# A two-layer graph kernel: bias products of the first group placed elsewhere, carrier products removed, and the second softmax's turns and products regrouped

**Profiler page.** One profiled execution on the slowest core, in us unless ns is written; L12 is line 12 of the kernel. 1 busy time (PEld: TensorE's weight loads), 2 busy tenths in 40 slices (PEclk: granted clock), 3 DMA queues, 4 the chain that ended last, 5 costly groups with the idle time before them and its releaser, 6 DMA issues.

```text
span 1780.3 us, 47520 instructions
## 1 busy us (share of the span) xinstructions
PE 1731.7 (97%) x18873; PEld 1015.2 (57%) x18873; DVE 1180.8 (66%) x3383; ACT 818.6 (46%) x1489; POOL 729.1 (41%) x992
## 2 busy tenths in 40 slices
PE   6789999999999999999999999999999999999989
PEld 3554655656565565655656465565656556565554
DVE  6876766767666675766767676675766767576651
ACT  4544445444454444445444454544445444444531
POOL 3234434444343443434343444443434353443422
PEclk9879999999999999999999999999999999999989
DMA  5210110001111000111100111000111100111000
GB/s 176 79 41 20 31 30 27 25 11 35 26 31 30 27 15 21 31 30 31 27 8 32 25 31 30 27 19 17 35 26 31 29 27 10 25 31 28 6 14 18
DMA packets 70798, 54.05 MB, mean 30 GB/s; under 512 B 47419, under 2 KB 70549, under 8 KB 70549
## 3 DMA queue, kind: packets, MB, share of 16 engines
q1 hardware_dynamic: 70548, 50.60, 10.3%
HBM read 25.01 MB, written 12.58 MB: 21 GB/s over the span
## 4 chain that ended last, share of the span: by engine, by line
PE 92%; DVE 3%; POOL 2%; issue 1%; ACT 1%; DMA 0%; POOLq 0%; SPq 0%; DVEq 0%; ACTq 0%
PE psum L1302 52%; PE psum L1368 19%; PE psum L1616 5%; PE psum L1479 3%; PE psum L1605 2%; PE psum L1384 2%; PE psum L1506 2%; PE psum L1490 1%; PE psum L1310 1%; PE psum L1658 1%; PE psum L1631 1%; POOL x L570 1%; PE psum L1577 1%; PE psum L1649 1%; PE psum L1339 1%
## 5 line engine op out<-in xcount | busy, mean ns | idle before, releaser
L516 POOL TENSOR_TENSOR hT_lo<-space_g,hT_hi 128x512 f16<-128x512 f32 x192 | 221.9, 1156 | 358.4 <-DVE hT_hi L851 358.4
L1302 PE MATMUL psum<-space_n,w_hi 128*128 128x512 f16 x1152 | 345.2, 381 | 2.3 <-DVE space_n L946 1.6
L650 ACT ACTIVATE space_g<-psum,vecs 128x512 f32<-128x512 f32 x192 | 131.9, 687 | 274.2 <-PE psum L1302 273.9
L508 POOL TENSOR_TENSOR rstd<-ve,minus_half 128x1 f32<-128x1 f32 (+1 forms) x192 | 116.3, 606 | 332.8 <-DVE neg_mean L928 330.4
L1368 PE MATMUL psum<-w_hi,hT_hi 128*128 128x384 f16 x768 | 251.0, 327 | 0.0
L1368 PE MATMUL psum<-w_hi,hT_lo 128*128 128x384 f16 x768 | 250.3, 326 | 0.0
L1368 PE MATMUL psum<-w_lo,hT_hi 128*128 128x384 f16 x768 | 250.3, 326 | 0.0
L1302 PE MATMUL psum<-space_n,w_lo 128*128 128x512 f16 x576 | 219.3, 381 | 0.0
L851 DVE CAST hT_hi<-space_g 128x512 f16<-128x512 f32 x192 | 83.0, 432 | 172.5 <-ACT space_g L650 172.5
L1302 PEld LDWEIGHTS psum<-space_n,w_hi 128*128 128x128 f16 x1152 | 107.5, 98 | 129.3 <-issue 6.8
L1302 PE MATMUL psum<-w_v_hi,space_t_hi 128*128 128x384 f16 (+1 forms) x384 | 127.1, 331 | 2.6 <-DVE space_t_lo L946 2.1
(11 more groups left out here) (257 smaller groups left out, 3989.9 us busy)
## 6 DMA issues: line engine op xcount, KB each, us to landing
vB<-space_v SPq DMA_DIRECT2D x256, 49.5 KB, 2.2
xin<-x_dram SPq DMA_DIRECT2D x16, 768.0 KB, 4.9
out_dram<-resid SPq DMA_DIRECT2D x64, 192.0 KB, 1.9
hT_hi<-L_ffn_W_dram SPq DMA_DIRECT2D x4, 576.0 KB, 4.0
adj_in<-adj_dram SPq DMA_DIRECT2D x16, 128.0 KB, 4.7
hT_lo<-L_ffn_W_dram SPq DMA_DIRECT2D x3, 576.0 KB, 4.6
hT_hi<-L_gnn_Wv_dram SPq DMA_DIRECT2D x1, 576.0 KB, 5.8
hT_hi<-L_gnn_Wk_dram SPq DMA_DIRECT2D x1, 576.0 KB, 6.9
```

Source lines behind the costliest of these rows:

```text
L508: steps.done(pl.tensor_tensor(rstd[:, t, :], ve[:, t, :], minus_half[:, 0:n], ALU.pow))
L516: pl.tensor_tensor(hT[1][:, m, :], gel[m % 2][:, :], hT[0][:, m, :], ALU.subtract)\
L650: act.activation(gel[m % 2], bank(6 + m % 2), ACT.Gelu, bias=bf1[:, m:m + 1])\
L1302: last = pe.matmul(o, lhs(k, a), rhs(k, b), start=(n == 0), stop=(n == total_ - 1))
```

**Timings so far.**

| | before |
|---|---|
| time, median of 3 | 1781.99 us (1781.6 to 1785.94) |
| profiled execution | 1782.09 us, span 1780.3 us |
| TensorE busy | 1731.7 us (97%) |
| VectorE, ScalarE, GpSimd busy | 66%, 46%, 41% |
| chain that ended last | TensorE 92%, VectorE 3%, GpSimd 2% |
| 36.5 to 125 us (most of group 0), TensorE busy | 69.5 of 88.5 us |
| granted TensorE clock, 36.5 to 59, 59 to 92, 92 to 125 us | 0.81, 0.86, 0.75 |
| 151 to 257 us (one group), TensorE busy | 105.8 of 106 us, granted clock 1.00 |

**Computes.**

```python
x = x + gnn(layernorm(x), adj)        # masked attention over the 64 nodes of a graph, 12 heads
normed = ln(x) * g1 + b1
scores = sigmoid(normed @ Wr + br)
idx = top_k(-scores, 10)              # the ten lowest-scored nodes of a graph
attn_out = softmax(q(normed) k(normed)^T / sqrt(32)) v(normed) @ Wo + bo    # used at idx only
w = scores / (sum(scores) + 1e-6)
pooled = einsum('bl,bld->bd', w, normed)
mix_out = (normed + scores[..., None] * pooled[:, None, :]) @ Wm + bm
h = x + where(mask(idx), attn_out, mix_out)
out = h + gelu(ln(h) @ W1 + bf1) @ W2 + bf2
```

**Modification.**

- The bias products run in another order (`BIASES`) and at other places of group 0, each over 32 or 128 equal columns instead of one, and VectorE's sums and rests of the weights move with them; the order of some rests, of ScalarE's high parts and of the loads of a few rows changes.
- The carriers go. The waits that they stood behind are now taken before one of the last products of the work ahead (`ahead_of`, `ahead_of_last`).
- The second softmax's probabilities are no longer padded: two graphs side by side (120 by 128) are turned at once, four turns instead of eight. A graph's context product then uses the 64 rows of its nodes, so two graphs stand in two row groups and write two PSUM banks.
- GpSimd's clearing of the padded buffer goes; ScalarE's copy and VectorE's rest of the turned probabilities are one instruction each instead of two.

Cut to its core:

```diff
-        p2z = space_g[0:SROWS, :, :].rearrange("p a (b k) -> p (a b) k", k=P)
-        p2T = [space_n[:, GB * NODES + h * GB * SROWS // 2:GB * NODES + (h + 1) * GB * SROWS // 2].bitcast(F16)
-               .rearrange("p (b r) -> p b r", r=SROWS) for h in range(2)]
+        p2T = [space_n[:, GB * NODES + h * TILES * SROWS // 2:GB * NODES + (h + 1) * TILES * SROWS // 2].bitcast(F16)
+               .rearrange("p (t r) -> p t r", r=SROWS) for h in range(2)]
...
-            return psum[HD * i:HD * i + HD, CX_BANK:CX_BANK + KC, 0:GB * HQ * TOPK].rearrange(
-                "p c (b k) -> p c b k", k=HQ * TOPK)[:, :, :, TOPK * i:TOPK * i + TOPK]
+            return psum[HD * i:HD * i + HD, CX_BANK:CX_BANK + 2, 0:KC * TILES * HQ * TOPK].rearrange(
+                "p b (c k) -> p c b k", k=HQ * TOPK)[:, :, :, TOPK * i:TOPK * i + TOPK]
...
-        LOWS = {"vector": [*range(FFN_2), FFN_2 + 1, FFN_2 + 2], "pool": [FFN_2, FFN_2 + 3]}
+        LOWS = {"vector": [GNN_V, GNN_K, GNN_Q, FFN_V, FFN_M, FFN_K, FFN_Q, FFN_O, *range(FFN_1, FFN_2), FFN_2 + 1,
+                           FFN_2 + 2], "pool": [FFN_2, FFN_2 + 3]}
+        BIASES = [FFN_V, FFN_K, FFN_Q, FFN_M, FFN_O, *range(FFN_1, FFN_2)]
...
+        def bias_columns(n, m):
+
+            start, width = {FFN_V: (0, 32), FFN_K: (128, 32), FFN_Q: (224, 32)}.get(n, (0, P))
+            return start + m * width, width
...
+                    load_rows()
                     load_w(FFN_1 + 2)
                     load_w(FFN_1 + 3)
-                    load_rows()
...
-                pl.wait_ge(s["z_set"], count(g, 1, 1))
-                rest(1)
-                pl.memset(space_g[0:SROWS, :, :], 0.0).then_inc(s["p2z_clear"], 1)
...
-                half_bank = GB // 2 * SROWS
-                for i in range(2):
-                    act.copy(p2T[0].rearrange("p (h b) r -> p h (b r)", h=2)[:, i, :], bank(PT2_BANK + i, width=half_bank))\
-                       .then_inc(s["p2T_hi"], 1)
+                turned2 = bank(PT2_BANK, width=TILES * SROWS).rearrange("p (t r) -> p t r", r=SROWS)
+                act.copy(p2T[0], turned2).then_inc(s["p2T_hi"], 1)
...
-                    high(2 * KC)
+                    high(3 * KC)
...
-                    if c == KC - 1 and FFN_O <= n < FFN_1:
+                    if c == KC - 1 and n in (FFN_K, FFN_Q):
...
-                if first:
-                    bias_sums(FFN_V)
...
-                if first:
-                    bias_sums(FFN_M)
...
+                if first:
+                    bias_sums(FFN_V)
...
-                    bias_sums(FFN_1)
-                also(1)
+                    bias_sums(FFN_M)
+                    bias_sums(FFN_O)
...
-                also(2)
...
-                also(2)
                 dve.wait_ge(s["p2_exp"], count(g, 1, 1))
                 steps.done(dve.tensor_reduce(den2[:, :], p2, AX_X, ALU.add))
                 steps.settle()
                 steps.done(dve.reciprocal(rden2[:, :], den2[:, :]))
                 steps.settle()
-                dve.wait_ge(s["p2z_clear"], count(g, 1, 1))
-                for b in range(2):
-                    o = NODES * b
-                    last = dve.tensor_tensor(
-                        p2z.rearrange("p (t b) k -> p t b k", b=2)[:, :, b, o:o + NODES],
-                        p2.rearrange("p (t b) n -> p t b n", b=2)[:, :, b, :],
-                        rden2[:, :].rearrange("p (t b) -> p t b", b=2)[:, :, b].unsqueeze(2)
-                        .to_broadcast([SROWS, TILES, NODES]), ALU.mult)
-                last.then_inc(s["p2_set"], 1)
+                dve.tensor_tensor(p2, p2, rden2[:, :].unsqueeze(2).to_broadcast([SROWS, GB, NODES]), ALU.mult)\
+                   .then_inc(s["p2_set"], 1)
...
-                also(2)
-                half_bank = GB // 2 * SROWS
-                for i in range(2):
-                    dve.wait_ge(s["p2T_hi"], count(g, 2, i + 1))
-                    p2v = [p2T[h].rearrange("p (h b) r -> p h (b r)", h=2)[:, i, :] for h in range(2)]
-                    last = dve.tensor_tensor(p2v[1], bank(PT2_BANK + i, width=half_bank), p2v[0], ALU.subtract)
-                last.then_inc(s["p2T_lo"], 1)
+                if first:
+                    bias_sums(FFN_1 + 1)
+                also(1)
+                dve.wait_ge(s["p2T_hi"], count(g, 1, 1))
+                turned2 = bank(PT2_BANK, width=TILES * SROWS).rearrange("p (t r) -> p t r", r=SROWS)
+                dve.tensor_tensor(p2T[1], turned2, p2T[0], ALU.subtract).then_inc(s["p2T_lo"], 1)
                 if more:
                     y_stats(g + 1, 3)
                 if first:
                     bias_sums(FFN_1 + 2)
+                also(2)
...
-                if first:
-                    bias_sums(FFN_1 + 3)
-                also(3)
                 mix_part(2)
                 mix_part(3)
+                if first:
+                    bias_sums(FFN_1 + 3)
+                also(KC)
...
-                    lows(2 * KC)
+                    lows(4 * KC)
...
-            def product(o, lhs, rhs, terms, before_term=None):
+            def product(o, lhs, rhs, terms, ahead_of={}):
 
                 n, total_ = 0, 3 * len(terms)
                 for k in terms:
-                    if before_term is not None:
-                        before_term(k)
                     for a, b in ((0, 0), (0, 1), (1, 0)):
+                        if n in ahead_of:
+                            ahead_of[n]()
                         last = pe.matmul(o, lhs(k, a), rhs(k, b), start=(n == 0), stop=(n == total_ - 1))
                         n += 1
                 return last
...
                     by = b2 if n >= FFN_1 else b1
                     for m in range(KC):
                         for c in range(KC):
-                            last = pe.matmul(ps[:, m:m + 1], W[:, c, m * P:(m + 1) * P], by[:, c:c + 1],
-                                             start=(c == 0), stop=(c == KC - 1))
+                            o, width = bias_columns(n, m)
+                            last = pe.matmul(ps[:, o:o + width], W[:, c, m * P:(m + 1) * P],
+                                             by[:, c:c + 1].to_broadcast([P, width]), start=(c == 0), stop=(c == KC - 1))
...
-            def feed2(f, t, part):
+            def feed2(f, t, part, ahead_of_last=None):
...
+                        if ahead_of_last is not None and n == (part + 1) * PART * 3 - 1:
+                            ahead_of_last()
...
-            def turn_pair(src, t, o, ready, g, signal):
-
-                pe.wait_ge(ready, count(g, TILES, t + 2))
-                if not isinstance(g, int):
-                    pe.matmul(psum[:, o[0], 0:2], ident_h[:, :], ident_h[:, 0:2], start=True, stop=True)
+            def turn_pair(src, t, o, signal):
...
+            def front_ready(g):
+
+                pe.wait_ge(s["y_ready"], count(g, TILES, TILES))
+                if not (isinstance(g, int) and g == 0):
+                    pe.wait_ge(s["mix_read"], count(g - 1, TILES, 3))
+
+            def front_turns():
 
                 for t in range(0, TILES, 2):
-                    if t == 2 and not (isinstance(g, int) and g == 0):
-                        pe.wait_ge(s["mix_read"], count(g - 1, TILES, 3))
-                    turn_pair(y, t, T1_BANKS[t // 2], s["y_ready"], g, s["t1_ps"])
+                    turn_pair(y, t, T1_BANKS[t // 2], s["t1_ps"])
...
-                    if t < 2:
-                        also(FFN_V + t)
-                also(FFN_O)
+                    if t < 3:
+                        also(BIASES[t])
...
-                also(FFN_K)
+                also(FFN_M)
...
-                also(FFN_Q)
...
-                also(FFN_1)
+                also(FFN_O)
...
-                also(FFN_1 + 1)
...
+                also(FFN_1)
...
+                also(FFN_1 + 1)
+
+                def p2_ready():
+                    pe.wait_ge(s["YT_set"], count(g, 1, 1))
+                    pe.wait_ge(s["p2_set"], count(g, 1, 1))
+
+                fill(FILL[10], p2_ready)
+                for t in range(TILES):
+                    pair = p2[:, 2 * t:2 * t + 2, :].rearrange("p b n -> p (b n)")
+                    last = pe.transpose(psum[:, PT2_BANK, t * SROWS:(t + 1) * SROWS], pair,
+                                        const[0:SROWS, C_ID:C_ID + SROWS])
+                last.then_inc(s["pt2_ps"], 1)
                 also(FFN_1 + 2)
...
                 for t in range(TILES):
                     for c in range(KC):
-                        o = psum[:, CX_BANK + c, 2 * t * HQ * TOPK:2 * (t + 1) * HQ * TOPK]
+                        col = (c * TILES + t) * HQ * TOPK
                         for n, (i, j) in enumerate(((0, 0), (0, 1), (1, 0))):
-                            last = pe.matmul(o, v2[i][:, t, c * P:(c + 1) * P],
-                                             p2T[j][:, 2 * t:2 * t + 2, c * HQ * TOPK:(c + 1) * HQ * TOPK],
-                                             start=(n == 0), stop=(n == 2))
```

(160 more changed lines are left out.)

**Predicted.** TensorE was taken to bound the kernel, busy 97% of the span with 92% of the chain. Savings of 6.6 + 1.4 + 4.5 + 12 - 4 = 20.5 us gave about 1761 us, range 1749 to 1774.

**Effect.** The edit cost 2.8% of the run time.

The changed kernel takes 1834.46 us (median of 4, 1832.46 to 1835.63) where the kernel before takes 1782.55 us: ratio 1.0282, 95% interval 1.0269 to 1.0295, 52 us slower. The profiled execution took 1832.46 us, its span is 1830.7 us.

What follows compares the result with a forecast made beforehand.

Steps and rivals of the forecast that it cites:

- only what TensorE itself no longer does counts: Groups 1 to 15: TensorE's queue hardly idles, so only work removed from TensorE itself was to save time.
- its slower case: Context products at 40 ns each cost 25 us more, late loads hold group 1 for 10 us; ends near 1796 us.
- late loads: End of group 0: last two W2 loads wait for VectorE's splits, ScalarE starts group 1 late; about 4 us lost.
- Turning the second softmax half as often: Every group: eight turning products become four, saving half of 0.82 us, 6.6 us over 16 groups.
- Context products: Every group: 36 products of 80 columns become 72 of 40, 1.29 us to 1.2 us, 1.4 us less in all.
- The carriers: The 56 carriers go, counted at 80 ns each although their mean is 172 ns: 4.5 us saved.
- 12 us of gain: Group 0: bias products move to where TensorE waits, and splits leave the second softmax's chain and the mix; about 12 us.

**Why the prediction was wrong.**

The forecast was 1761 us (range 1749 to 1774), and the kernel took 1834.46 us. The cause of the loss is one deleted line. With the buffer that GpSimd cleared, its wait for `z_set` went too, the signal that VectorE has finished the ranking behind `diag`. So GpSimd's four adds on `x1` ran beside VectorE's four writes of `diag` (an identity times the scores, which TensorE spreads over the partitions). A write took 826 ns instead of 250, and TensorE waited 1.9 us for them in every group. With that wait alone put back the kernel took 1777.59 us, 57 us less; with only those adds moved ahead in the kernel before, 1828.73 us, 45 us more.

Step by step:

- In the full groups "only what TensorE itself no longer does counts", because its queue hardly idles. This is the step that failed. A full queue says how much time TensorE spends waiting, not how close its next operand comes. In group 1 of the kernel before, `diag` was done at 198.95 + 0.74 = 199.69 us, and its product started at 200.19: half a microsecond of room. The writes grew by 3.12 - 0.74 = 2.4 us, and 2.4 - 0.5 gives the wait of 1.9 us. The forecast gave GpSimd's clearing and its wait no term, so it did not ask what that wait had kept apart. Neither its slower case (context products at 40 ns, late loads) nor its sum had this. The terms of that slower case add up to 1794 us, not 1796.
- The clock added to it. In nine of 13 groups the 6.3 us behind the wait ran at a granted clock of 0.73, and 18 products took 5.42 instead of 3.88 us in the one looked at; those groups last 109.3 to 109.7 us, the others 107.6 to 108.0, and 105.6 with the wait for `z_set` back, where the clock stays at 1.00.
- Turning the second softmax half as often: 0.41 us a group expected and seen (0.82 to 0.41). Context products (72 of half the size instead of 36): 0.09 us a group expected; they fell from 1.29 to 1.00 us and the next product rose from 1.46 to 1.57, so 0.18. The Trainium skill, TensorEngine Tiling (Array Packing), Key Properties, says that a change of the tiling mode drains the engine; the 0.11 us behind these products, which use 64 rows, agrees with it.
- The carriers, the two-column products ahead of two turns: 4.5 us expected, nothing found on balance. Before, the products of `keys`, the first turn, the second carrier and the second turn took 7.79 + 0.52 + 0.11 + 0.52 = 8.94 us (the first carrier has 0.00 in the chain). With the carriers gone it is 7.58 + 0.52 + 0.32 + 0.52 = 8.94 us: the one product that now stands between the turns takes 0.32 us, which uses up the 0.11. At the turn of `y` the time up to the first part behind it is 2.70 us before and 2.71 with the `z_set` wait back, because the scatter products wait there for VectorE's rest of the turned `y`. The 172 ns that a carrier had on average in the list of instructions were not its price on the chain.
- Group 0: 12 us of gain expected and 4 us of loss by late loads. The late loads were real: moving six of VectorE's splits ahead, with the wait back, won 3.6 us. The gain was not: in that kernel (1773.97 us) the scores of group 1 begin at 150.53 us against 151.02 before. The bias products on the chain sum to 17.6 us before (2.13 + 1.28 + 4.08 + 2.33 + 1.90 + 1.90 + 2.10 + 1.92) and to 18.9 us there (2.13 + 0.70 + 3.98 + 3.98 + 4.05 + 2.01 + 2.01): they moved, but two of them now stand between the scores at 3.98 us, where the first of that shape takes 2.13, in a stretch (36.5 to 59 us) whose granted clock is 0.62 instead of 0.81. Before, the clock read 0.50 from 40.2 to 46.4 us and 0.96 from there to 52 us; now it reads 0.50 while both of these run (42.4 to 51.2 us). VectorE's splits moved too: those in the second softmax fell from 4.2 to 0.5 us of the chain, and those ahead of the turn of `y` rose from 1.8 to 5.7. So the 12 us is a second step that failed: what left one place on the chain came back at another. Other places or widths for them were not tried alone, and what keeps the clock low stays open.

So with the wait back and the splits moved the gains come to 9.5 us (1783.51 to 1773.97), where 20.5 were counted; the deleted wait, which hid them, cost 57.

On the collision itself the Trainium skill, SBUF — State Buffer, section Who interferes with whom, says that VectorE and GpSimd share one pair of SBUF ports as a lock, that VectorE's `tensor_scalar` can take it when it runs in a two-port mode, and that the one that comes second waits. The traces agree: the SBUF-to-SBUF `tensor_scalar` writes went from 250 to 826 ns beside the adds, the adds stayed at 3.85 us, and instructions that read their tensor from PSUM kept 0.28 us. In which mode the writes ran no trace shows.

**What to carry to other kernels.**

Before deleting a wait along with the work that it guarded, list what stands behind it in that queue: it will start earlier, and what it then runs beside is part of the price. When an engine is busy 97% of the time, look up for each operand from another engine how long before its use it is ready: here half a microsecond of room was too little for a delay of 2.4 us, and every group stalled. When the mean of an instruction rises at an unchanged shape, as here from 250 to 826 ns, look at what the other engines run at that moment.

**What the runs showed of the hardware.**

- With GpSimd's adds let go right behind `diag`, a VectorE instruction of four elements a partition took 860 ns on average instead of 170: it met the last add, from SBUF to SBUF, and ended with it (316.90 and 316.92 us). There the other engine's instruction set how long it took, not its own size. GpSimd is not always spared: in group 0 of that run four adds took 4.81 us instead of 3.85, beside VectorE's rests of a weight.
- The loss on TensorE was larger than the wait: 1.9 us of waiting came with a granted clock of 0.73 over the next 6.3 us in nine of 13 groups, about 1.7 us more (109.3 to 109.7 against 107.6 to 108.0 us).
- A carrier of two columns with a mean of 172 ns in the list has 0.00 us in the chain where full products stand ahead of it and 0.11 us between two turns; without it, a full product in that place takes up the same 0.11 us.
